# First layer's lookup indices: four slices as plain int32 rows cast on ScalarE and spread by TensorE, five by casting DMA, with new instruction orders

**Trace summary.** One profiled execution on the slowest core, in us unless ns is written; L12 is line 12 of the kernel. 1 busy time (PEld: TensorE's weight loads), 2 busy tenths in 40 slices (PEclk: granted clock), 3 DMA queues, 4 the chain that ended last, 5 costly groups with the idle time before them and its releaser, 6 DMA issues.

```text
span 365.6 us, 5479 instructions; the slowest of 8 cores (362.4 to 365.6 us)
## 1 busy us (share of the span) xinstructions
PE 316.5 (87%) x1975; PEld 194.1 (53%) x1975; DVE 263.1 (72%) x405; ACT 191.7 (52%) x332; POOL 151.5 (41%) x147
## 2 busy tenths in 40 slices
PE   0673799999999899669987899998899999998975
PEld 0131556677667788548866677776433323322224
DVE  3854559996999998898494876777888888840013
ACT  1470547844354734136564334433677777777671
POOL 2510429884555696161565699975101000010000
PEclk9999569999999999959898999999999999999999
DMA  6999800000049200061567860000000000000001
GB/s 136 110 174 190 175 0 3 0 2 0 3 117 288 78 2 1 0 177 51 172 154 173 195 115 0 0 2 1 3 0 2 3 0 3 0 2 2 0 0 59
DMA packets 21733, 21.88 MB, mean 60 GB/s; under 512 B 3514, under 2 KB 18634, under 8 KB 21706
## 3 DMA queue, kind: packets, MB, share of 16 engines
q1 hardware_dynamic: 20810, 20.37, 23.0%
q0 software_dynamic: 896, 1.16, 3.4%
HBM read 19.75 MB, written 3.78 MB: 64 GB/s over the span
## 4 chain that ended last, share of the span: by engine, by line
PE 43%; DVE 9%; ACT 3%; issue 2%; DMA 1%; ACTq 0%
PE ps L1553 8%; PE ps L1535 7%; PE ps L1543 5%; PE ps L54 4%; PE ps L55 3%; PE ps L56 3%; PE ps L1465 2%; PE ps L1510 2%; PE ps L1514 2%; PE ps L1512 2%; ACT parts L1729 2%; DMA q_stack<-m_rows 1%; DVE half_max L1840 1%; DVE parts L1954 1%; PE ps L1562 1%
## 5 line engine op out<-in xcount | busy, mean ns | idle before, releaser
L1729 ACT ACTIVATE parts<-ps 128x512 f32<-128x512 f32 x128 | 65.8, 601 | 23.2 <-PE ps L1535 23.2
L1930 DVE TENSOR_REDUCE half_max<-ps 128x1 f32<-128x512 f32 x90 | 56.0, 682 | 8.3 <-PE ps L1543 8.0
L1535 PE MATMUL ps<-q_stack,k_stack 99*128 99x512 bf16 x128 | 45.3, 382 | 4.6 <-ACT parts L1729 3.2
L852 DVE TENSOR_SCALAR mask<-region,entry 128x2048 bf16<-128x2048 bf16 (+1 forms) x36 | 34.0, 978 | 11.8 <-DMA region<-idx_rows 8.1
L476 PE MATMUL ps<-mask,table 128*32 128x512 bf16 (+1 forms) x432 | 29.6, 398 | 8.8 <-DVE mask L852 8.8
L1840 DVE TENSOR_REDUCE half_max<-ps 128x1 f32<-128x512 f32 x38 | 26.1, 687 | 12.1 <-PE ps L1465 12.1
L1553 PE MATMUL ps<-parts,v_sb 128*32 128x512 f32 x256 | 34.1, 605 | 0.1
L1543 PE MATMUL ps<-k_stack,q_stack 96*128 96x512 bf16 x90 | 33.7, 380 | 0.4 <-DVE half_max L1930 0.4
L1535 PEld LDWEIGHTS ps<-q_stack,k_stack 99*128 99x128 bf16 x128 | 11.7, 97 | 39.2 <-ACT parts L1729 24.7
L54 PE MATMUL ps<-xt_hi,gu_hi 128*128 128x512 f32 (+2 forms) x56 | 28.3, 506 | 1.3 <-DVE qkv L1861 1.3
L1372 POOL TENSOR_TENSOR m_parts<-neg_max,zeros 128x16 bf16<-128x16 f32 x4 | 0.9, 219 | 63.7 <-DVE neg_max L1926 63.7
(11 more groups left out here) (246 smaller groups left out, 812.1 us busy)
## 6 DMA issues: line engine op xcount, KB each, us to landing
k_stack<-k_parts SPq DMA_DIRECT2D x24, 128.0 KB, 3.5
k_parts<-parts SPq DMA_DIRECT2D x4, 384.0 KB, 2.7
q_stack<-q_parts SPq DMA_DIRECT2D x24, 64.0 KB, 3.1
region<-in_gate_w SPq DMA_DIRECT2D x2, 704.0 KB, 8.9
region<-in_up_w SPq DMA_DIRECT2D x2, 704.0 KB, 7.0
dn<-in_down_w SPq DMA_DIRECT2D x1, 1408.0 KB, 9.4
region<-idx_rows SPq DMA_DIRECT2D x4, 312.0 KB, 12.9
x_sb<-in_x SPq DMA_DIRECT2D x2, 512.0 KB, 7.8
```

The lines of the kernel that those rows point to most:

```text
L852: dve.tensor_scalar(mask[:, n % MASKS, :, 0:cols], idx[:, :, lo:lo + cols], entry[:, g:g + 1], None, ALU.is_equal).then_inc(mask_ok, 1)
L1535: pe.matmul(ps[:, n % 3, :], k_stack[hg][0:ROWS + PART, j, s * P:(s + 1) * P], q_stack[hg][0:ROWS + PART, j, :], start=True, stop=True).th ...
L1729: act.activation(probs[:, s % 2, j, :], ps[:, (HG * t + j) % 3, :], ACT.Exp, scale=1.0 / HD ** 0.5).then_inc(exp_ok, 1)
L1930: dve.tensor_reduce(half_max[:, g % 2, u:u + 1], ps[:, max_bank(g, u), :], AX.X, ALU.max, negate=True).then_inc(reduced, 1)
```

**Old kernel.**

| what | value |
|---|---|
| time, median of 3 runs | 367.83 us (367.53 to 369.46) |
| the profiled execution's own time | 367.36 us |
| its span on the slowest core (cores: 362.4 to 365.6) | 365.6 us |
| PE busy, of the span | 316.5 us (87%) |
| DVE busy | 263.1 us (72%) |
| ACT busy | 191.7 us (52%) |
| POOL busy | 151.5 us (41%) |
| software DMA queue (the casting DMAs) | 896 packets, 1.16 MB |
| first layer | about the first 150 us |

**Computes.**

```python
# L0: x is (4, 1024, 256) float32; the result is x + attention(xn) + ffn(xn)
xn = _layernorm(x)
query, keys, values = lin(h, Wq, bq), lin(h, Wk, bk), lin(h, Wv, bv)   # h = layer norm of xn
qw = exp(lin(query, Wqa, bqa) * scale); qw = qw / cumsum(qw)
mixed_keys = cumsum(qw * query) * keys
kw = exp(lin(mixed_keys, Wka, bka) * scale); kw = kw / cumsum(kw)
attention = cumsum(kw * mixed_keys) * values
# ffn: every weight is an entry of a table of 16 floats, named by an int32 index
gate = xn @ lut[gate_idx].T                                            # gate_idx, up_idx (688, 256)
up = xn @ lut[up_idx].T
ffn = (silu(gate) * up) @ lut[down_idx].T                              # down_idx (256, 688)
# L1: ordinary attention with 16 heads plus a routed and a shared expert FFN, unchanged here
```

**Modification.** Four slices (0, 1, 6, 2, the first four looked up) are loaded as int32 by the ordinary queue into a part of `idx` that is not yet in use, cast by ScalarE (`shrink_rows`) and spread by TensorE. Five slices (3, 7, 8, 4, 5) keep the casting DMA, now in three pieces; it is issued after two weight splits on GpSimd and after the third load of rows. Padding columns are dropped (`FLAT0` from 4544 to 4320). The weight loads and the orders of all engines are changed; the vectors' semaphore counts the fourth load of rows too.

```diff
-FLAT0 = 4 * (F0 - F0C[-1]) + 2 * KD * WIDE_LAST + C0 * D
+FLAT0 = 4 * (F0 - F0C[-1]) + KD * WIDE_LAST + C0 * D
-REPEATED = 2
-PIECES = [(GU0, GU0 + 512), (1024, 2048), (GU0 + 512, FLAT0), (2048, GU0)]
+REPEATED = 4
+PIECES = [(1536, 2048), (GU0 + 512, FLAT0), (2048, GU0)]
+    raw_rows = [idx[:, i, GU0 + 512:FLAT0].bitcast(I32) for i in range(REPEATED)]
-    first_rows = hid[:, 1, :].bitcast(BF16)
+    first_rows = hid[:, 1, :].bitcast(BF16).rearrange("p (s f) -> p s f", s=2)
+    REPEAT_BANKS = ((4, 5, 6, 7), (2, 3, 4, 5), (6, 7, 2, 3), (6, 7, 2, 3))
-    VECTORS = 7
-    W_GROUP = {WQ: (0, 1), WQA: (1, 1), WK: (2, 3), WKA: (2, 3), WV: (2, 3)}
+    VECTORS = 9
+    W_GROUP = {WQ: (0, 3), WQA: (1, 3), WK: (2, 3), WKA: (2, 3), WV: (2, 3)}
+    ROWS_IN = ((rows_in, 2), (w_in[0], 3), (w_in[1], 3), (vectors_in, VECTORS))
...
     @block.sync
+        def load_rows(i):
+            lo = SLICES[LOOK[i]][0]
+            for h in range(2):
+                sp.dma_start(raw_rows[i][h * HALF_P:(h + 1) * HALF_P, :], a["idx"][0:HALF_P, h, lo:lo + 512]
+                             ).then_inc(ROWS_IN[i][0], 16)
+        load_rows(0)
         sp.dma_start(lut[:], a["lut"]).then_inc(small_in, 16)
...
         load_weight(WQ, "q")
+        load_rows(1)
         load_weight(WQA, "qa")
+        load_rows(2)
...
+        load_rows(3)
+        load_weight(WK, "k")
+        load_weight(WV, "v")
+        load_weight(WKA, "ka")
         copy_indices(0)
-        load_weight(WK, "k")
-        load_weight(WKA, "ka")
+        wait(sp, rows_small, REPEATED)
         copy_indices(1)
-        load_weight(WV, "v")
         copy_indices(2)
-        copy_indices(3)
...
     @block.gpsimd
-        cast_first(0)
...
-        pool.wait_ge(x_first_in, 16)
-        pool.wait_ge(rows_in, 2 * 16)
-        cast_first(1)
-        pool.wait_ge(x_second_in, 16)
+        weight_low(WQ)
+        weight_low(WQA)
+        pool.wait_ge(*rows_landed(2))
         for i in range(len(PIECES)):
             cast_indices(i)
-        weight_low(WQ)
-        weight_low(WQA)
...
     @block.tensor
         repeat_rows(0)
+        pe.wait_ge(table_ok, 1)
+        look_up(0, range(0, 1))
         repeat_rows(1)
-        pe.wait_ge(table_ok, 1)
-        look_up(0, range(0, 2))
+        look_up(0, range(1, 3))
+        repeat_rows(2)
...
+        repeat_rows(3)
+        look_up(2, range(0, 4))
+        first_queries(0, 0)
...
     @block.scalar
+        def shrink_rows(i):
+            act.wait_ge(*rows_landed(i))
+            wait(act, repeat_ps, 4 * (i - 1))
+            act.activation(first_rows[:, i % 2, :], raw_rows[i], ACT.Copy).then_inc(rows_small, 1)
+        shrink_rows(0)
         copy_repeated(0, 0)
         copy_repeated(0, 1)
-        copy_repeated(1, 0)
         weight_high(WQ)
-        copy_repeated(1, 1)
-        copy_repeated(1, 2)
+        shrink_rows(1)
+        weight_high(WQA)
...
+        copy_repeated(1, 0)
+        shrink_rows(2)
+        copy_repeated(1, 1)
+        shrink_rows(3)
...
+        copy_repeated(1, 2)
+        copy_repeated(1, 3)
         normalise(0, 0)
+        copy_repeated(2, 0)
+        weight_high(WK)
+        copy_repeated(2, 1)
+        weight_high(WKA)
+        turned_high(0, 0)
+        keep_high(0)
+        weight_high(WV)
         normalise(0, 1)
-        turned_high(0, 0)
+        copy_repeated(2, 2)
         keep_high(1)
-        weight_high(WK)
+        copy_repeated(2, 3)
         normalise(1, 0)
+        copy_repeated(3, 0)
+        turned_high(0, 1)
+        copy_repeated(3, 1)
+        turned_high(0, 2)
+        copy_repeated(3, 2)
+        copy_repeated(3, 3)
         keep_high(2)
...
     @block.vector
-        masks(0, range(0, 2))
         dve.wait_ge(x_second_in, 16)
         statistics(1, x_rows)
-        masks(0, range(2, 3))
+        masks(0, range(0, 1))
...
+        masks(1, range(0, 4))
+        turned_low(0, 0)
+        keep_low(0)
+        keep_low(1)
         masks(2, range(0, 4))
-        turned_low(0, 0)
-        keep_low(1)
-        masks(3, range(0, 2))
+        turned_low(0, 1)
+        turned_low(0, 2)
+        masks(3, range(0, 1))
         keep_low(2)
...
```

More of the change, by code:

```diff
@@ L248, in run_layer0 @@
     acc_banks = (4, 5)
-    def repeat_bank(i, b):
-        return (2, 3, 4, 5)[b] if i else 4 + b
+    REPEAT_BANKS = ((4, 5, 6, 7), (2, 3, 4, 5), (6, 7, 2, 3), (6, 7, 2, 3))
     def turn_bank(t):
@@ L271, in rows_of @@
         return rows0(g % C0)
-    names = ("rows_in small_in order_in vectors_in x_first_in x_second_in constants ident_zero ident lut_parts eyes table repeat repeat_ps copied_act copied_dve mask "
+    names = ("rows_in rows_small small_in order_in vectors_in x_first_in x_second_in constants ident_zero ident lut_parts eyes table repeat repeat_ps copied_act copied_dve mask "
              "mask_used high low x_rows stat_step root normed x_turned x_hi x_lo bias_ps bias "
@@ L276, in run_layer0 @@
              "hid_lo down x_ffn add_ps x1 x1_rows routing").split()
-    (rows_in, small_in, order_in, vectors_in, x_first_in, x_second_in, constants, ident_zero, ident_ok, lut_ok, eyes_ok,
+    (rows_in, rows_small, small_in, order_in, vectors_in, x_first_in, x_second_in, constants, ident_zero, ident_ok, lut_ok, eyes_ok,
      table_ok, repeat_ok, repeat_ps, copied_act, copied_dve, mask_ok, mask_used, high_ok, low_ok, x_rows, stat_step, root, normed, x_turned, x_hi_ok, x_lo_ok,
@@ L281, in run_layer0 @@
      x1_ok, rows_ok, routing_ready) = (sem(f"l0_{n}") for n in names)
-    w_in = [sem("l0_w_in"), sem("l0_w_in_second"), sem("l0_w_in_later")]
-    VECTORS = 7
-    W_GROUP = {WQ: (0, 1), WQA: (1, 1), WK: (2, 3), WKA: (2, 3), WV: (2, 3)}
+    w_in = [sem("l0_wq_rows_in"), sem("l0_wqa_rows_in"), sem("l0_w_in_later")]
+    VECTORS = 9
+    W_GROUP = {WQ: (0, 3), WQA: (1, 3), WK: (2, 3), WKA: (2, 3), WV: (2, 3)}
+    ROWS_IN = ((rows_in, 2), (w_in[0], 3), (w_in[1], 3), (vectors_in, VECTORS))
     def weights_of(w):
@@ L289, in weights_of, with rows_landed @@
         return w_in[group], loads * 16
+    def rows_landed(i):
+        signal, loads = ROWS_IN[i]
+        return signal, loads * 16
     idx_cast = [sem(f"l0_idx_cast{i}") for i in range(len(PIECES))]
@@ L346, in _ @@
     def _(pool):
[L347 to L351, removed]
         def cast_indices(i):
@@ L402, in _ @@
         split_low(0, 0, 0)
-        split_low(0, 0, 1)
         routing_fills(pool, routing, routing_ready)
@@ L407, in _ @@
         pool.wait_ge(routing_ready, 8)
-        hidden_low(0)
-        pool.wait_ge(hid_lo_ok, 1)
         routing_rows(pool, routing, routing_ready, 1)
         pool.wait_ge(routing_ready, 10)
-        times(0, 0)
-        pool.wait_ge(times_ok, 1)
         routing_rows(pool, routing, routing_ready, 2)
         pool.wait_ge(routing_ready, 12)
+        hidden_low(0)
+        split_low(0, 0, 1)
+        hidden_low(1)
+        times(0, 0)
         split_low(0, 1, 0)
-        hidden_low(1)
         weighted(0, 0)
@@ L420, in _ @@
         hidden_low(2)
+        split_low(0, 1, 1)
         weighted(0, 1)
-        split_low(0, 1, 1)
         hidden_low(3)
         times(0, 2)
+        split_low(1, 0, 0)
         times(0, 3)
-        split_low(1, 0, 0)
+        split_low(1, 0, 1)
         weighted(0, 2)
-        split_low(1, 0, 1)
         hidden_low(4)
         weighted(0, 3)
-        pool.wait_ge(weight_ok, 4)
+        times(1, 0)
+        pool.wait_ge(times_ok, 5)
         hidden_low(5)
         pool.wait_ge(hid_lo_ok, 6)
-        times(1, 0)
         split_low(1, 1, 0)
+        times(1, 1)
+        split_low(1, 1, 1)
         weighted(1, 0)
-        split_low(1, 1, 1)
         hidden_low(6)
-        times(1, 1)
         weighted(1, 1)
+        hidden_low(7)
         times(1, 2)
-        hidden_low(7)
+        hidden_low(8)
         weighted(1, 2)
+        hidden_low(9)
         times(1, 3)
-        hidden_low(8)
-        hidden_low(9)
+        weighted(1, 3)
         hidden_low(10)
-        weighted(1, 3)
-        pool.wait_ge(weight_ok, 8)
+        pool.wait_ge(hid_lo_ok, 11)
         hidden_low(11)
@@ L455, in repeat_rows @@
         def repeat_rows(i):
-            pe.wait_ge(rows_in, (i + 1) * 2 * 16)
+            pe.wait_ge(rows_small, i + 1)
             for b in range(4):
-                if i and b >= 2:
+                if i == 2 and b < 2:
+                    pe.wait_ge(copied_dve, b + 1)
+                elif i == 1 and b >= 2:
                     pe.wait_ge(copied_act, b - 1)
-                pe.matmul(ps[:, repeat_bank(i, b), :], repeat[:, b, :], first_rows[:, i * 512:(i + 1) * 512], start=True,
+                elif i >= 2:
+                    pe.wait_ge(copied_act, b + 1 if i == 2 else 7 + b)
+                pe.matmul(ps[:, REPEAT_BANKS[i][b], :], repeat[:, b, :], first_rows[:, i % 2, :], start=True,
                           stop=True).then_inc(repeat_ps, 1)
@@ L495, in bias_of_norm @@
             pe.wait_ge(vectors_in, VECTORS * 16)
-            pe.wait_ge(*((copied_act, 4) if w == WQ else (bias_ok, 3)))
```

(246 more changed lines are left out.)

7 lines of the change are left out of this document (removed).

**Effect.** New time over old: 0.9725, so faster.

The changed kernel takes 358.69 us (median of 4 runs, 358.24 to 359.5), the kernel before 368.64 us beside it; the ratio is 0.9725, with a 95% interval of 0.9686 to 0.9764. That is 9.9 us less; against the kernel before as it ran beside the experiments (367.54 and 367.72 us) it is 8.9 to 9.0 us, so some 9 us is the firmer figure. The profiled execution took 359.5 us, with a span of 357.7 us on the slowest core (354.9 to 357.7).

A forecast was written before the change was run, and what follows sets the result against it. The prediction took index arrival to bound the kernel up to about 43 us, then TensorE. Its terms, 6.5 us (earlier projection) + 2.2 (clock) - 2 (stalls), made about 7 us less: 361 us, range 355.5 to 367.

The forecast's parts named there:

- The kernel is bound by the arrival of its indices up to 43 us, then by TensorE.: Whole kernel: index arrival sets the time up to about 43 us, afterwards TensorE, busy 92.1 of 94 us from 56 us.
- The second half: After about 43 us: TensorE bounds the kernel, so what it gains early should reach the end.
- The first half: Up to about 43 us: index arrival bounds the kernel; VectorE stands 2.88 and 5.26 us for the third and fourth slices.
- 1.4 MB less to transfer, 7 us.: Front transfers: the change takes some 1.4 MB out, estimated from sizes in the diff, 7 us at 201 GB/s.
- ScalarE sets the new pace: third slice near 28 us, fourth near 34 us, first projection near 34 us.: Front: some 7 us of added ScalarE work sets the pace; fourth slice from 37, projection from 43.3 us, to near 34.
- 6 to 7 us of that remain; half of the 4.3 us of slow clock; less 2 us for stalls in the middle.: First layer: of 9 us at the projection 6.5 remain, plus 2.2 for clock, minus 2 for stalls: about 7 us.
- the first term: First projection: 9 us earlier, less two or three us of lookup and bias work now behind it, leaving 6 to 7.
- The clock's term: TensorE after the idle stretch: 12.7 us at 0.66 would save 4.3 us at full clock; half counted, 2.2 us.
- The stalls: Reordered middle, where casts start some 5 us later: new stalls, 2 us taken off the gain.
- The two terms: First layer: 6.5 us from the earlier projection and 2.2 us from the clock, before 2 us off for stalls.
- The casting DMA's pieces land late and stall the last five lookups: 371 us.: Last five slices' lookups: late casting pieces stall all engines by 10 us; slower by over 0.5% had chance 0.08.

The follow-up runs named there:

- the new front: Changed kernel with all engines' orders put back to those of before from about 45 us to the end of the first layer: 359.61 us, ratio 0.9777.

**Why the prediction was right in its time and partly wrong in its reasons.**

**The main cause.** In the kernel before, the SyncE queue issued nothing from 9.2 to 16.9 us, since its next item, a copy of cast indices, waited for the first cast; the key, second key and value weights stood behind it. The value weights were issued at 25.1 us into full DMA engines, and ScalarE, which splits the three weights on one semaphore, stood 10.3 us for them until 38.3 us, with normalising, the next transposes' copies and thus the first projection (43.3 us) behind it. On all eight cores the projection followed the split of the key weights by 5.00 to 5.02 us. The change issues these loads ahead of that wait. With this alone moved in the old kernel it took 360.70 us against 367.72 us (ratio 0.9812), where the whole change gives 0.9725; with this alone moved back in the changed kernel it took 376.21 us (more than the loads alone are worth, as ScalarE's new order puts the slices' copies behind those weights).

The forecast was 361 us, 7 us less, from the new path of the indices; measured were 358.69 us and some 9 us less. That the time fell into the range of 355.5 to 367 us is in part luck: the forecast put nothing down to the order of the weight loads, which alone is worth 7.0 us and without which the rest of the change left the kernel slower than before.

**"The kernel is bound by the arrival of its indices up to 43 us, then by TensorE."** The second half held: from 47 to 142.56 us TensorE is idle for 1.5 us, and the first layer ends 9.47 us earlier. The first half is the step that failed. VectorE did stand 2.88 and 5.26 us for the third and fourth slices, but the weights ended last. With 22 matmuls put into the gap in front of the fourth slice the kernel took 368.28 us, unchanged; TensorE then stood 2.7 to 3.3 us in front of the projection on all cores but one, whose weights came early; its span was 357.7 us, those of the others 361.6 to 367.5 us. The prediction named ScalarE's wait of 10.3 us for the value weights, but did not follow it to the load's issue.

**"1.4 MB less to transfer, 7 us."** Reads from HBM did fall by 1.39 MB (19.75 to 18.36), writes by 0.31 MB; what the DMA queues' packets carried fell by 0.81 MB (21.88 to 21.07), which at the 201 GB/s used would be 4 us. But the kernel with only the weight loads moved transfers as much as the one before and won 7.0 of some 9 us. The volume alone was not tried.

**"ScalarE sets the new pace: third slice near 28 us, fourth near 34 us, first projection near 34 us."** Measured on the slowest core: 30.5, 35.4 and 34.3 us, so the third slice came 2.5 us later than forecast, and later than before (27.7 us). ScalarE was busy for all of the 7.25 us from 27 us on, which fits with its setting the pace; no run took work off it. The 9 us at the projection came, but most of them by the order of the loads: with that alone moved the projection starts at 35.6 to 37.9 us on eleven of sixteen cores.

**"6 to 7 us of that remain; half of the 4.3 us of slow clock; less 2 us for stalls in the middle."** The idle time fell by 6.90 us, as the first term had it. The clock's term was mis-sized: granted at 0.66 for 12.7 us before, on the slowest core it was 1.00 through the whole front after, so all of the 4.3 us can be counted and not half. Added matmuls took some of it (two groups of four were busy 1.04 and 1.34 us); net, busy time fell by 2.57 us. The stalls did not come: with casts started at 18.2 instead of 11.3 us VectorE waits for none of their pieces, since these casts and copies land 5.8 us (median) after their issue instead of 10.6 us. The two terms give the 9.47 us of the first layer; 7 were forecast. The new orders of the middle and end are worth nothing that could be measured by themselves (367.62 us against 367.54 us), and 0.9 us at most by the medians behind the new front (359.61 against 358.69 us).

**"The casting DMA's pieces land late and stall the last five lookups: 371 us."** This did not occur, for the same reason: the pieces landed sooner after their issue.

**What the new index path does.** With only the weight loads moved, cores in one execution started their first projection anywhere from 35.6 to 40.8 us: four at 35.6 to 36.5 us, and four at 40.0 to 40.8 us, where TensorE got the second slice, which comes by a casting DMA, 2.3 to 6 us later. The moved loads cause this lateness themselves: with them in their old place that slice took 4.3 to 5.8 us from the issue of its cast to TensorE, with them moved 5.3 to 9.9 us. In the changed kernel, whose first four slices use no casting DMA, the projection starts at 33.3 to 35.8 us on all cores. The slowest core's time counts. Over eight executions with only the loads moved the middle of the eight cores took 355.9 to 356.9 us and the slowest 357.2 to 362.6 us; over four of the changed kernel it was 355.8 to 356.4 and 356.5 to 357.7 us. So evenness is most of what the new path adds, some 2 us (360.70 to 358.69 us). By the ratios it is 0.9% (0.9812 to 0.9725; the intervals, 0.9770 to 0.9854 and 0.9686 to 0.9764, just fail to touch), but the second ratio stands beside the slower of the medians of the kernel before (368.64 us). Whether two plain slices would do as well as four was not tried.

ScalarE runs its list in order: while it stood for the value weights, nothing behind them ran. The Trainium skill, PSUM — Partial Sum Buffer, Engine vs sequencer instructions, calls the queues of ScalarE, VectorE and GpSimd "strict FIFO". With the loads moved back in the changed kernel, ScalarE's wait of 16.60 us in front of slices that were ready agrees.

**What to carry to other kernels.**

When an engine waits for a DMA, look up when that DMA was issued, and what the issuing queue was waiting for just before: a wait in the middle of a queue delays every load behind it, however independent. Moving such loads ahead takes one edit, but look at what they then run beside: here they made a casting DMA land later. Where several engines wait in one stretch, closing one gap proves little; the one to close is the last to end. A distance in time that is the same on every core (here 5.0 us from the weights' split to the projection) shows which one that is, and so does a core that happened to get its data early. With eight cores and the slowest one counting, read the spread of an event over the cores as well as its time.

**What the runs showed of the hardware that was not expected.**

Gaps in front of the projection can cost twice. With 22 matmuls put into the gap in front of the fourth slice in the old kernel, up to 37 us, one core stood 2.87 us later on and had a granted clock of 0.67 (a mix of the levels 2.4 and 1.2 GHz) in 43.3 to 56 us; another core, without that wait, had 1.00. Matmuls of 512 columns took 0.63 us on the first and 0.39 on the second. What such a gap costs varies: of the seven cores that stood 2.7 to 3.3 us, six had 0.61 to 0.73 in that stretch and one 0.94. The Trainium skill, TensorE: Matmul & The Clock Gate, Part 1, says that the throttled state is the default and that activity releases it; the two cores fit with that.

In one execution of the kernel with only the weight loads moved, the same casting DMA landed in time for TensorE at 14.4 us on one core and at 19.8 us on its neighbour. In the changed kernel the plain loads of rows let the first projection start within 2.5 us on all eight cores. With the loads in their old place TensorE got this cast at 13.5 to 15.1 us on all 24 profiled cores, so it is the loads issued beside it that make it late and uneven. By what means, no run here shows. The Trainium skill, DMA: Bandwidth & Descriptors, Issuing engines are not separate DMA queues, says that transfers of all issuing engines interleave on the same 16 DMA engines; in the execution named their busy share from 9 to 17 us was 0.88 to 1.06 on seven cores, which fits with that, but 0.63 on the eighth, whose cast was late as well.
